# A decoder layer with routed experts: clearing in pieces, a second payload buffer, the token row added by its first expert, and new orders of the engines

### Which function is being tuned?

```python
def _layernorm(x, axis=-1, eps=1e-05):
    m = jnp.mean(x, axis=axis, keepdims=True)
    v = jnp.var(x, axis=axis, keepdims=True)
    return (x - m) / jnp.sqrt(v + eps)

def _L0_attn_ref(x, W_qkv, W_o):                 # 16 heads of 8, scale 8 ** -0.5
    q, k, v = jnp.split(x @ W_qkv.T, 3, axis=-1)   # each split into heads
    scores = jnp.einsum('bhqd,bhkd->bhqk', q, k) * scale
    scores = scores - slopes * rel                 # alibi, one slope per head
    scores = jnp.where(causal_mask, jnp.finfo(scores.dtype).min, scores)
    out = jnp.einsum('bhqk,bhkd->bhqd', jax.nn.softmax(scores, axis=-1), v)
    return out.transpose(0, 2, 1, 3).reshape(b, s, d) @ W_o.T
...
def _moe(x, Wg, W1, b1, W2, b2):                 # E = 8, TOP_K = 2, CAPACITY = 256
    xf = x.reshape(b * s, d)
    probs = jax.nn.softmax(xf @ Wg, axis=-1)
    vals, idx = jax.lax.top_k(probs, TOP_K)
    w = vals / (jnp.sum(vals, axis=-1, keepdims=True) + 1e-09)
    for k in range(TOP_K):
        oh = jax.nn.one_hot(idx[:, k], E, dtype=jnp.int32)
        pos = jnp.cumsum(oh, axis=0) - 1 + counts[None, :]
        keep = (oh == 1) & (pos < CAPACITY)
        counts = counts + jnp.sum(keep.astype(jnp.int32), axis=0)
        combine = combine + w[:, k][:, None] * keep.astype(jnp.float32)
    for e in range(E):
        h = jax.nn.gelu(xf @ W1[e] + b1[e])
        ye = h @ W2[e] + b2[e]
        out = out + combine[:, e][:, None].astype(xf.dtype) * ye
    return out.reshape(b, s, d)
...
x = _layernorm(x + _L0_attn_ref(x, W_qkv, W_o))        # x: 4 x 512 x 128, float32
x = _layernorm(x + _L0_xattn_ref(x, ctx, ctx, ...))    # ctx: 4 x 77 x 128, 16 heads
x = _layernorm(x + _moe(x, Wg, W1, b1, W2, b2))
```

### What does the change do?

- `clear` becomes eight events: four of 256 KB of slots and four of 256 KB of `y_d`, placed between other loads. Only the second half of `y_d` is cleared; the first half is written with x2 (`x2o`), and the tensor `x2_d` is gone.
- The payload and the slot numbers have two buffers, taken in turn by batches.
- In the expert that is a token's first choice (row number under 2048) the token's row is added to the weighted result; `with_x2` is that condition, and the token rows of second choices are multiplied to zero. The last layer norm adds two loaded arrays instead of three, on VectorE alone; GpSimd's addition is gone.
- The final loads are issued by SyncE (first half) and ScalarE (second half).
- A one-column Gelu on ScalarE stands ahead of the experts.
- All five engine orders are new.

Of the orders the diff shows GpSimd's and SyncE's.

```diff
--- before.py
+++ after.py
 ORDER_POOL = """
-q1:1 k1:1 q2:1 k2:1 q3:1 k3:1 q4:1 k4:1 s:0:0 xk1:0 xk2:0 xk3:0 q1:2 xk4:0 k1:2 q2:2 k2:2 s:0:1 q3:2 k3:2 q4:2 k4:2 s:0:2 s:0:3 s:1:0 s:1:1
-q1:3 k1:3 q2:3 k2:3 w:0:s q3:3 s:1:2 bias:0 k3:3 q4:3 k4:3 xq1:0 xq2:0 s:1:3 xq3:0 xq4:0 s:2:0 xs:0:0 xs:0:1 s:2:1 w:1:s s:2:2 xq1:1 xq2:1
-xq3:1 xq4:1 s:2:3 w:0:x bias:1 pay:0 xs:1:0 xs:1:1 s:3:0 send:0:0 send:0:1 s:3:1 send:0:2 w:2:s send:0:3 s:3:2 xq1:2 w:1:x xq2:2 bias:2
-pay:1 xq3:2 xq4:2 s:3:3 xs:2:0 send:1:0 xs:2:1 send:1:1 send:1:2 w:3:s send:1:3 xq1:3 xq2:3 xq3:3 xq4:3 w:2:x bias:3 pay:2 xs:3:0 xs:3:1
-send:2:0 send:2:1 send:2:2 send:2:3 w:3:x pay:3 send:3:0 send:3:1 send:3:2 send:3:3
+q1:1 k1:1 q2:1 k2:1 q3:1 k3:1 q4:1 k4:1 s:0:0 xk1:0 xk2:0 xk3:0 q1:2 k1:2 q2:2 k2:2 q3:2 k3:2 q4:2 k4:2 s:0:1 xk4:0 s:0:2 s:0:3 s:1:0 s:1:1
+s:1:2 q1:3 k1:3 q2:3 k2:3 q3:3 s:1:3 q4:3 k3:3 k4:3 s:2:0 w:0:s bias:0 xq1:0 xq2:0 s:2:1 xq3:0 xq4:0 s:2:2 xs:0:0 s:2:3 w:1:s xs:0:1 s:3:0
+xq1:1 xq2:1 xq3:1 xq4:1 s:3:1 xs:1:0 s:3:2 w:2:s s:3:3 w:0:x bias:1 pay:0 xs:1:1 xq1:2 xq2:2 xq3:2 xq4:2 send:0:0 send:0:1 xs:2:0 send:0:2
+xs:2:1 send:0:3 w:1:x bias:2 w:3:s pay:1 xq1:3 xq2:3 xq3:3 xq4:3 send:1:0 send:1:1 xs:3:0 send:1:2 w:2:x xs:3:1 send:1:3 pay:2 bias:3
+send:2:0 send:2:1 send:2:2 w:3:x send:2:3 pay:3 send:3:0 send:3:1 send:3:2 send:3:3
 """
 
 ORDER_SP = """
-fq:0:0 fk:0:0 fq:0:1 fk:0:1 fq:0:2 fk:0:2 consts rows fq:1:0 fk:1:0 fq:1:1 fk:1:1 fq:1:2 fk:1:2 tok:0 xrows d:0:0 fxk:0:0 fxk:0:1 fxk:0:2
-later clear d:0:1 d:0:2 d:0:3 fq:2:0 fk:2:0 d:1:0 fq:2:1 fk:2:1 fq:2:2 fk:2:2 d:1:1 tok:1 d:1:2 fx:0:0 fx:0:1 fx:0:2 d:1:3 d:2:0 xd:0:0
-fq:3:0 fk:3:0 fq:3:1 xd:0:1 fk:3:1 fq:3:2 fk:3:2 tok:2 d:2:1 fx:1:0 fx:1:1 fx:1:2 d:2:2 d:2:3 x2o:0 xd:1:0 xd:1:1 W1:0 W1:1 d:3:0 W1:2 W1:3
-W1:4 d:3:1 tok:3 W1:5 W1:6 W1:7 fx:2:0 x2o:1 d:3:2 fx:2:1 fx:2:2 d:3:3 W2:0 xd:2:0 W2:1 xd:2:1 W2:2 W2:3 W2:4 W2:5 fx:3:0 W2:6 fx:3:1 fx:3:2
-W2:7 x2o:2 xd:3:0 xd:3:1 x2o:3
+fq:0:0 fk:0:0 fk:0:1 fq:0:2 fk:0:2 fq:0:1 consts rows fq:1:0 fk:1:0 fq:1:1 fk:1:1 fq:1:2 fk:1:2 tok:0 later d:0:0 fxk:0:1 xrows fxk:0:0
+clear:0 fxk:0:2 d:0:1 clear:1 d:0:2 clear:2 clear:3 clear:4 d:0:3 clear:5 d:1:0 clear:6 clear:7 fk:2:1 fq:2:0 fq:2:1 fq:2:2 fk:2:2 d:1:1
+fk:2:0 d:1:2 d:1:3 tok:1 d:2:0 fx:0:0 fx:0:1 fk:3:2 fx:0:2 fk:3:1 d:2:1 fq:3:1 fk:3:0 fq:3:0 fq:3:2 d:2:2 tok:2 d:2:3 xd:0:0 fx:1:0 xd:0:1
+fx:1:1 fx:1:2 W1:0 d:3:0 W1:1 d:3:1 W1:2 W1:3 W1:4 tok:3 xd:1:0 W1:5 d:3:2 W1:6 W1:7 d:3:3 x2o:0 xd:1:1 fx:2:0 fx:2:1 fx:2:2 W2:0 W2:1 W2:2
+xd:2:0 W2:3 xd:2:1 W2:4 W2:5 x2o:1 W2:6 W2:7 fx:3:0 fx:3:1 fx:3:2 xd:3:0 x2o:2 xd:3:1 x2o:3
 """
...
-        x2_d = dram("x2_d", (B * S, D))
+        warm = sb("warm", [P, 1])
-        pay = sb("pay", [P, 2, NT, ROW])
+        pay = sb("pay", [P, 2, 2, NT, ROW])
-        slot = sb("slot", [P, 2, NT], U32)
+        slot = sb("slot", [P, 2, 2, NT], U32)
+        with_x2 = sb("with_x2", [P, E, 2])
-        homes = (x_t[:], early[:, 0:B * S], early[:, B * S:2 * B * S],
-                 stack_xq[0][:].bitcast(F32).rearrange("p j s -> p (j s)"))
+        homes = (x_t[:], early[:, 0:B * S], stack_xq[0][:].bitcast(F32).rearrange("p j s -> p (j s)"))
...
                     sp.dma_start(stack_xk[ALIBI::8], a["c_zero"][:, :, 0:BC]).then_inc(xk_in, 16)
                 if name == "clear":
-                    slots = slots_d.rearrange("(n p) c -> p n c", p=P)
-                    sp.dma_start(slots, a["c_empty"].unsqueeze(1).broadcast_to(list(slots.shape))).then_inc(cleared, 16)
-                    for k in range(2):
-                        y = y_d[k * B * S:(k + 1) * B * S, :].rearrange("(p n) c -> p (n c)", p=64)
-                        sp.dma_start(y, a["c_zeros"]).then_inc(cleared, 16)
+
+                    i = what[1]
+                    if i < SLOT_CLEARS:
+                        n = E * CAP // SLOT_CLEARS
+                        slots = slots_d[i * n:(i + 1) * n, :].rearrange("(n p) c -> p n c", p=P)
+                        sp.dma_start(slots, a["c_empty"].unsqueeze(1).broadcast_to(list(slots.shape))).then_inc(cleared, 16)
+                    else:
+                        n = B * S // Y_CLEARS
+                        first = B * S + (i - SLOT_CLEARS) * n
+                        y = y_d[first:first + n, :].rearrange("(p n) c -> p (n c)", p=64)
+                        sp.dma_start(y, a["c_zeros"]).then_inc(y_cleared, 16)
                 if name == "tok":
...
-                    sp.dma_start(x2_d[b * S:(b + 1) * S, :].rearrange("(t p) d -> p t d", p=P), pay[:, 0, :, 0:D]).then_inc(x2_out, 16)
+                    sp.dma_start(y_d[b * S:(b + 1) * S, :].rearrange("(t p) d -> p t d", p=P), pay[:, b % 2, 0, :, 0:D]).then_inc(x2_out, 16)
...
-            sp.wait_ge(cleared, 16 * CLEARS)
-            rows = lambda t, k, b: t[(k * B + b) * S:(k * B + b + 1) * S, :].rearrange("(p t) d -> p t d", p=P)
-            sp.wait_ge(x2_out, 16 * B)
-            for b in range(B):
-                sp.dma_start(fin[0][:, b], rows(x2_d, 0, b)).then_inc(x2_in, 16)
-                for k in range(2):
-                    sp.dma_start(fin[1 + k][:, b], rows(y_d, k, b)).then_inc(fin_in[b], 16)
+                sp.dma_start(fin[0][:, b], rows(y_d, b)).then_inc(fin_in[b], 16)
-                sp.dma_start(rows(out, 0, b), fin[3][:, b]).then_inc(fin_out, 16)
+                sp.dma_start(rows(out, b), fin[2][:, b]).then_inc(fin_out, 16)
...
+            act.wait_ge(small_ready, 1)
+            nc.scalar.activation(warm[:], minus_half[:, 0:1], ACT.Gelu_apprx_tanh)
...
+            wait_values(act, "x", B - 1, 3)
+            act.wait_ge(y_sent, 32 * E)
+            for b in range(B):
+                act.dma_start(fin[1][:, b], rows(y_d, B + b)).then_inc(fin_in[b], 16)
-                    last = nc.scalar.activation(fin[3][:, b, t, :], fin[0][:, b, t, :], ACT.Identity,
+                    last = nc.scalar.activation(fin[2][:, b, t, :], fin[0][:, b, t, :], ACT.Identity,
...
+                dve.wait_ge(kept, e + 1)
-                    last = V.tensor_scalar(ys[:, e, t, :], yb[:, i, t, :], xs[:, e, t, D:D + 1], None, ALU.mult)
+                    last = V.scalar_tensor_tensor(ys[:, e, t, :], yb[:, i, t, :], xs[:, e, t, D:D + 1], xs[:, e, t, 0:D], ALU.mult, ALU.add)
...
-                    if b:
-                        dve.wait_ge(sent, 16 * 2 * NT * b)
-                        V.tensor_tensor(pay[:, c, :, D], stat4[:, 3 + c, :], stat4[:, 7, :], ALU.mult)
-                        V.tensor_copy(pay[:, c, :, D + 1], row_id[:, c, :])
+                        V.tensor_tensor(pay[:, b % 2, c, :, D], stat4[:, 3 + c, :], stat4[:, 7, :], ALU.mult)
+                        V.tensor_copy(pay[:, b % 2, c, :, D + 1], row_id[:, c, :])
-                    if b:
-                        dve.wait_ge(sent, 16 * 2 * NT * b)
-                    step(V.tensor_copy(slot[:], slotf[:]), last=True)
+                    step(V.tensor_copy(slot[:, b % 2], slotf[:]), last=True)
...
-                    if kind == "x" and b:
-                        dve.wait_ge(sent, 16 * 2 * NT * b)
-                        dve.wait_ge(x2_out, 16 * b)
-                        wait_full(dve, ("X2", b - 1))
+                    if kind == "x" and b >= 2:
+                        dve.wait_ge(sent, 16 * 2 * NT * (b - 1))
+                        dve.wait_ge(x2_out, 16 * (b - 1))
+                        wait_full(dve, ("X2", b - 2))
-                        last = V.tensor_scalar(x1[:, t, :] if kind == "s" else pay[:, 0, t, 0:D], r[kind][:, t, :], mv[kind][:, t, 0:1],
+                        last = V.tensor_scalar(x1[:, t, :] if kind == "s" else pay[:, b % 2, 0, t, 0:D], r[kind][:, t, :], mv[kind][:, t, 0:1],
...
                 V.tensor_copy(xs_t[:, e, :], p_d[0][:, e % 2, 0:CAP]).then_inc(xs_read, 1)
                 if e % 2 == 0:
                     V.tensor_copy(yrow[:, e:e + 2, :], xs[:, e:e + 2, :, D + 1])
+                    V.tensor_scalar(with_x2[:, e:e + 2, :], xs[:, e:e + 2, :, D + 1], float(B * S), None, ALU.is_lt).then_inc(with_step, 1)
+                dve.wait_ge(with_step, e // 2 + 1)
+                for t in range(2):
+
+                    last = V.tensor_scalar(xs[:, e, t, 0:D], xs[:, e, t, 0:D], with_x2[:, e, t:t + 1], None, ALU.mult)
+                last.then_inc(kept, 1)
                 if e >= 2:
                     weigh(e - 2)
             weigh(E - 2)
             weigh(E - 1)
 
-            dve.wait_ge(x2_in, 16 * B)
             for b in range(B):
-                dve.wait_ge(fin_added, b + 1)
+                dve.wait_ge(fin_in[b], 32)
                 V.tensor_tensor(fin[0][:, b], fin[0][:, b], fin[1][:, b], ALU.add).then_inc(fin_step, 1)
                 dve.wait_ge(fin_step, FIN_STEPS * b + 1)
                 for t in range(NT):
...
-                    g_.tensor_copy(pay[:, 1, :, 0:D], pay[:, 0, :, 0:D]).then_inc(pay_copied, 1)
+                    g_.tensor_copy(pay[:, b % 2, 1, :, 0:D], pay[:, b % 2, 0, :, 0:D]).then_inc(pay_copied, 1)
```

(56 more changed lines are left out.)

37 lines of the change are left out of this document (23 added, 14 removed).

### What does the profiler show before the change?

The page is one execution under the profiler, slowest core; times in us unless marked ns, Lnnn a source line. Parts: engine busy times, 40 slices in busy tenths (PEclk is TensorE's granted clock), DMA queues, the critical chain, the costliest instruction groups (busy, mean ns, idle before and its releaser), DMA issues.

```text
span 357.0 us, 7710 instructions
## 1 busy us (share of the span) xinstructions
PE 251.8 (71%) x3034; PEld 147.9 (41%) x3034; DVE 210.0 (59%) x530; ACT 165.9 (46%) x245; POOL 138.3 (39%) x233
## 2 busy tenths in 40 slices
...
DMA packets 32484, 33.88 MB, mean 95 GB/s; under 512 B 8521, under 2 KB 26490, under 8 KB 32224
## 3 DMA queue, kind: packets, MB, share of 16 engines
...
## 4 chain that ended last, share of the span: by engine, by line
PE 57%; DMA 10%; DVE 9%; issue 9%; ACT 7%; POOL 5%; SPq 2%; POOLq 0%; ACTq 0%; DVEq 0%
PE p_d L470 25%; PE p_out L470 18%; PE p_m L470 8%; DMA stack<-nm_rows 5%; ACT probs L729 3%; PE p_m L602 2%; SPq L376 2%; ACT probs_x L740 2%; DMA w_qkv<-in_w_qkv_t 1%; POOL slots_d L1102 1%; DVE pay L983 1%; DVE negmax L932 1%; PE p_m L624 1%; DVE fin_stats L1008 1%; PE p_m L610 1%
## 5 line engine op out<-in xcount | busy, mean ns | idle before, releaser
L729 ACT ACTIVATE probs<-p_d 128x1024 f32<-128x1024 f32 x80 | 80.0, 1027 | 38.6 <-PE p_d L470 38.2
L470 PE MATMUL p_d<-stack 64*128 64x256 bf16 (+3 forms) x512 | 71.4, 316 | 22.6 <-DMA stack<-nm_rows 10.3
L470 PE MATMUL p_d<-c_bf 64*128 64x64 bf16 (+1 forms) x1024 | 58.0, 211 | 0.0
L470 PEld LDWEIGHTS p_d<-c_bf 64*128 64x128 bf16 x1024 | 48.4, 99 | 14.9 <-issue 2.7
L470 PEld LDWEIGHTS p_d<-stack 64*128 64x128 bf16 x512 | 26.1, 98 | 52.3 <-issue 15.6
L930 DVE TENSOR_REDUCE negmax<-p_d 128x2 f32<-128x1024 f32 x32 | 38.5, 1220 | 14.3 <-PE p_d L470 14.1
L470 PE MATMUL p_out<-probs,v_s 128*32 128x256 f32 (+3 forms) x512 | 45.5, 453 | 0.0
L1102 POOL DMA_INDIRECT slots_d<-pay,slot x32 | 31.8, 993 | 30.6 <-issue 30.4
L932 DVE TENSOR_REDUCE negmax<-p_d 128x2 f32<-128x768 f32 x32 | 30.5, 955 | 20.2 <-PE p_d L470 19.8
L740 ACT ACTIVATE probs_x<-p_d 77x1024 f32<-77x1024 f32 x32 | 31.6, 1020 | 10.3 <-PE p_d L470 10.1
L1071 POOL CAST nm_parts<-negmax 128x16 bf16<-128x16 f32 x16 | 3.2, 198 | 78.4 <-DVE negmax L935 78.4
...
## 6 DMA issues: line engine op xcount, KB each, us to landing
...
slots_d<-in_c_empty SPq DMA_DIRECT2D x1, 1040.0 KB, 13.0
...
```

What stands on the lines that cost most here:

```text
L470: return nc.tensor.matmul(dst, lhs, rhs, start=start, stop=stop)
L729: nc.scalar.activation(probs["s"][:, g % 2, u, :], two_banks(("E", b, g, u))[:].rearrange("p e n -> p (e n)"), ACT.Exp, scale=SCALE).then_ ...
```

### What were the times without the change?

| | |
|---|---|
| time, median of 3 runs | 359.4 us (358.52 to 360.41) |
| profiled execution: time, span | 358.86 us, 357.0 us |
| busy TensorE / VectorE / ScalarE / GpSimd | 251.8 / 210.0 / 165.9 / 138.3 us |
| TensorE busy, span 30 to 62 us | 19.08 of 32.00 us, mean granted clock 0.71 |
| span 62 to 120, 120 to 180, 180 to 204 us | 55.21 of 58.00, 57.47 of 60.00, 22.60 of 24.00 us, clock 0.99 to 1.00 |
| span 222 to 250, 250 to 270, 270 to 297 us | 15.72 of 28.00, 13.04 of 20.00, 3.23 of 27.00 us, clock 0.50 to 0.70 |
| span 297 to 330 us (experts), 339 to 357 us (last layer norm) | 32.36 of 33.00, 0.00 of 18.00 us |
| clearing DMAs, issue to landing (median) | slots (1,040 KB) 13.0 us; rows of `y_d` (two of 1 MB) 14.5 us |

### What was predicted before the run?

The prediction took the early stretch as bound by the queue carrying the row maxima, then TensorE, then latency chains of batches 2 and 3. It summed -9 - 2 + 0.3 + 2 - 3 = -11.7 us to 347.7 us, range 340 to 355.

### What happened to the run time?

Faster: a run takes 3.8% less time than it did.

The changed kernel takes 347.12 us (median of 5 runs, 343.22 to 349.04) against 359.4 us: 12.3 us less, ratio 0.962 with a 95% interval of 0.9559 to 0.9682. The forecast was 347.7 us, 340 to 355.

A forecast was written before the change was run, and what follows sets the result against it.

The forecast's parts named there:

- The clearing, forecast at 9 us: Early stretch: less clearing, with maxima between quarter-megabyte pieces, wins 9 of the 10.3 us that TensorE stands idle.
- the place in SyncE's queue: Early stretch: head group 1's maxima land 12.38 us late because 3 MB of clearing stand ahead in SyncE's order.
- The third megabyte: Early clearing: a third of it is dropped, counted within the 9 us, with no size of its own.
- The end, forecast at 3.0 us and cut to 2: End of the chain: GpSimd's 1.26 us addition goes and two shifts shorten by 0.88 + 0.85 us; 2 us kept.
- The cut from 3.0 to 2: End of the chain: only 2 of the 3.0 us are kept, since loads may then set the pace.
- The 0.3 us for more VectorE work behind the last expert: Experts: extra VectorE work hides behind TensorE, except about 0.3 us that shows after the last expert.
- Sends of batches 1 and 2 on batch 3's chain: New GpSimd order: these sends stand ahead of batch 3's maxima and root; 2 us charged.
- the danger named for the other side: Batch 3's chain: both blocks of eight sends fall whole on it, adding 20 us, so 365.7 us; slower had chance 0.08.
- New orders, forecast at 3 us won before 204 us: Before 204 us: new engine orders may fill some TensorE gaps, 3 us won, the least certain term.

The follow-up runs named there:

- the run with the end alone: The changed kernel's code with old orders and 3 MB of clearing in one row as in the kernel before; 355.09 us beside that kernel's 359.09 us, ratio 0.9909.

### Why the time came out as forecast, and which steps missed

**The main cause.** The gain is 12.3 us, and two parts make it. In the kernel before, 3 MB of clearing were issued at 40.3 to 43.3 us, and the row maxima that the next scores need were issued at 45.30 us and landed 12.38 us later. TensorE stood idle for 8.8 us at once, 10.3 us in all. With nothing changed but the clearing cut into twelve pieces set among the maxima, same bytes and same orders, the kernel took 350.91 us beside 359.56 us: 8.65 us, and that wait of TensorE fell to 2.3 us. With the clearing left as it was and the rest of the new code in place, it took 355.09 us beside 359.09 us: 4.0 us. With the changed kernel and 3 MB put back in a row ahead of the maxima, as twelve issues, it took 358.97 us: nothing was left of the gain. That is 3 us more than the clearing gave; the twelve issues also held SyncE, so that maxima ready at 45.6 us were issued at 52.60 us, and how much that adds is not shown.

**The clearing, forecast at 9 us.** Right in size: 8.65 us measured. The reason given was too narrow. The prediction put the wait down to the place in SyncE's queue. With the three clearing DMAs issued by ScalarE at about the same time, the maxima stood in a queue without them and still took 8.42 us from issue to use. What held them is the clearing that the shared DMA engines had in hand: in the first 2.85 us behind the issue of the maxima only packets of clearing moved, and the packets of the maxima followed from 54.5 to 59.1 us, with clearing packets of 64 KB, 2.42 us each, among them up to 59.0 us. The Trainium skill says on the page "DMA: Bandwidth & Descriptors", section "Issuing engines are not separate DMA queues", that DMAs of all issuing engines run on the same 16 DMA engines and interleave. The trace agrees; with that interleaving a transfer of 32 KB took 8.42 us, where 1.9 us was the median in the kernel before. The same page, section "Queues, rings and completion order", states that the semaphore increment of a DMA lands only after every earlier write of its DMA engine, across queues. That can be no more than a small part of the wait here, for the packets themselves came late, the last at 59.1 us of the 59.6 us at which TensorE could go on.

And place alone is not enough either: with the whole clearing moved behind the four maxima, the kernel took 356.6 us, 5.7 us more than with pieces, though in its profiled execution, the fastest at 352.09 us, the wait was down to 1.5 us. Why is not settled. Nor is it shown how much of the 8.65 us comes from the smaller packets of the pieces (16 KB for 64 KB) and how much from their spacing.

**The third megabyte.** The prediction counted it with the clearing. Nothing shows a share of its own: pieces with all 3 MB gave 8.65 us, and the sum with the new end (12.65 us) is within the spread of what the kernel with 2 MB gave (13.0 us).

**The end, forecast at 3.0 us and cut to 2, less 0.3.** The parts were read rightly: the addition of 1.26 us went, and the shift that took 1.07 and 1.04 us takes 0.17 us. The cut from 3.0 to 2 was the mis-sized step. It feared that loads would set the pace; from batch to batch VectorE takes 2.28, 2.19 and 2.19 us where it took 2.30, 3.13 and 3.10 us, so they do not. Only the first load became longer, 3.55 us for 2.83 us. The trace gives 21.3 - 18.2 = 3.1 us, the run with the end alone 4.0 us (interval 1.6 to 5.0 us). In the traces of all four kernels with the new end this stretch is 18.0 to 18.2 us, in the four with the old end 21.3 to 22.6 us. The 0.3 us for more VectorE work behind the last expert were 0.1 us: from its last matrix product to the landing of its rows it is 6.1 us instead of 6.0 us.

**Sends of batches 1 and 2 on batch 3's chain, forecast at 2 us.** They cost batch 3 nothing in the profiled execution. On GpSimd (timeline: start us, us, operation, idle before and its releaser) the last send ahead of batch 3's root ends at 252.60 us, and the root then waits 2.47 us for VectorE; batch 3's first maxima start as VectorE delivers them, at 220.94 + 1.83 = 222.77 us, and its second wait 0.80 us for VectorE:

```profile
220.94 1.83 DVE L952 TENSOR_REDUCE negmax_x<-p_d 128x12 f32<-128x924 f32 x2 [0.75 <-PE p_d L473]
```
```profile
222.86 0.23 POOL L1089 CAST nm_parts_x<-negmax_x 128x32 bf16<-128x32 f32 x1
...
228.63 0.25 POOL L1089 CAST nm_parts_x<-negmax_x 128x32 bf16<-128x32 f32 x1 [0.80 <-DVE negmax_x L952]
...
251.63 0.97 POOL L1120 DMA_INDIRECT slots_d<-pay,slot  x1 [0.30 <-issue]
255.07 1.04 POOL L1099 TENSOR_TENSOR rstd_x<-var_eps_x,minus_half 128x4 f32<-128x4 f32 x1 [2.47 <-DVE var_eps_x L814]
```

So the charge of 2 us was not paid, and the danger named for the other side, sixteen sends falling whole on that chain, did not come.

**New orders, forecast at 3 us won before 204 us.** Missed: with the new code, pieces and the old orders the kernel took 346.53 us, with the new orders 347.12 us. In the traces the orders do much, but give it back. With pieces and the old orders and code the last value product of the self-attention ended at 203.14 + 1.58 = 204.7 us, with the new orders at 182.80 + 0.64 = 183.4 us (timelines of TensorE, the kernel with pieces alone, then the changed one):

```profile
203.14 1.58 PE L474 MATMUL p_out<-probs,v_s 128*32 128x384 f32 x24
```
```profile
182.80 0.64 PE L473 MATMUL p_out<-probs,v_s 128*32 128x256 f32 x8
```

But from there to the landing of the slots it was 288.2 - 204.7 = 83.5 us with the old orders and 284.3 - 183.4 = 100.9 us with the new. The kernel that has the new code and pieces too, and differs from the changed one in the orders alone, shows the same: 289.8 - 205.3 = 84.5 us. More of the cross-attention is left for the stretch in which chains of small steps rule, and TensorE runs there at a lower granted clock (windows from 204 to 250 us: length, busy TensorE, weight loads, VectorE, ScalarE, GpSimd, granted clock, DMA share, GB/s; the kernel with pieces alone, then the changed one):

```profile
204.00:250.00 46.00, 31.12 (x242) 14.05 (x234) 23.48 (x84) 21.52 (x30) 21.69 (x32) 0.74 0.31 90
```
```profile
204.00:250.00 46.00, 35.13 (x198) 15.01 (x196) 27.00 (x108) 17.02 (x25) 20.15 (x27) 0.57 0.14 40
```

Fewer matmuls (198 for 242) took more time (35.13 for 31.12 us) at 0.57 of full speed, nearer to 1.2 than to 2.4 GHz; the 128 products with the values of the cross-attention took 23.1 us in all instead of 18.7 us (20.1 us where only the orders differ). At the landing of the slots 3.9 us remain between these two traces in favour of the new orders, no more than the 3.9 us by which the changed kernel's profiled execution lies under its median.

**The sum.** The forecast of 11.7 us was met at 12.3 us. The terms were 9, 2, -0.3, -2 and 3; what the runs gave was 8.65 and 4.0, and nothing that can be told from zero for the orders with their sends. The misses cancel: the end gave 2.3 us more than counted, the orders with their sends 1 us less. That the total came so near is in part luck; the clearing's term is the one that was right on its own.
